# A new opening for the first token group, with a held weight queue and no block construct

**Trace summary.** The page is one execution under the profiler, slowest core; times in us unless marked ns, Lnnn a source line. Parts: engine busy times, 40 slices in busy tenths (PEclk is TensorE's granted clock), DMA queues, the critical chain, the costliest instruction groups (busy, mean ns, idle before and its releaser), DMA issues.

```text
span 318.7 us, 3985 instructions; the slowest of 8 cores (317.8 to 318.7 us)
## 1 busy us (share of the span) xinstructions
PE 313.9 (99%) x1427; PEld 261.4 (82%) x1427; DVE 199.7 (63%) x295; ACT 171.1 (54%) x279; POOL 197.6 (62%) x180
## 2 busy tenths in 40 slices
PE   8999999999999999999999999999999999999996
PEld 6898888888888888888888888888888888888885
DVE  4749987999455947795215785687423574775022
ACT  2699988665524697428114479544602459832100
POOL 3759999999943497356921189654870338747310
PEclk9999999999999999999999999999999999999999
DMA  6999131500115060400024042050025000000002
GB/s 182 310 293 344 61 97 39 176 24 0 66 70 130 2 194 4 119 15 0 35 99 132 2 127 71 0 134 1 1 88 169 8 1 2 0 0 0 2 33 99
DMA packets 11475, 24.92 MB, mean 78 GB/s; under 512 B 1216, under 2 KB 1472, under 8 KB 10944
## 3 DMA queue, kind: packets, MB, share of 16 engines
q1 hardware_dynamic: 11456, 24.67, 24.9%
HBM read 20.46 MB, written 4.21 MB: 77 GB/s over the span
## 4 chain that ended last, share of the span: by engine, by line
PE 98%; DVE 0%; ACT 0%; issue 0%
PE psum L964 30%; PE psum L963 30%; PE psum L965 30%; PE psum L985 4%; PE psum L970 2%; PE psum L979 1%; PE psum L1052 0%; PE psum L1051 0%; PE psum L1050 0%; ACT pair_hi L444 0%; DVE ka_hi L809 0%; DVE res L932 0%
## 5 line engine op out<-in xcount | busy, mean ns | idle before, releaser
L963 PE MATMUL psum<-pair_hi,w_hi 128*128 128x512 f32 x304 | 118.3, 389 | 0.0
L964 PE MATMUL psum<-pair_lo,w_hi 128*128 128x512 f32 x304 | 118.3, 389 | 0.0
L965 PE MATMUL psum<-pair_hi,w_lo 128*128 128x512 f32 x304 | 118.3, 389 | 0.0
L963 PEld LDWEIGHTS psum<-pair_hi,w_hi 128*128 128x128 f32 x304 | 57.1, 188 | 12.1 <-POOL pair_lo L276 0.2
L965 PEld LDWEIGHTS psum<-pair_hi,w_lo 128*128 128x128 f32 x304 | 57.1, 188 | 11.9
L964 PEld LDWEIGHTS psum<-pair_lo,w_hi 128*128 128x128 f32 x304 | 57.1, 188 | 11.7
L523 ACT ACTIVATE ex<-psum,vecs 128x512 f32<-128x512 f32 x32 | 24.8, 774 | 55.1 <-PE psum L965 55.1
L276 POOL TENSOR_TENSOR pair_lo<-pair_raw,pair_hi 128x512 fp32r<-128x512 f32 x32 | 41.3, 1313 | 7.7 <-ACT pair_hi L444 7.7
L775 DVE TENSOR_TENSOR_SCAN y_raw<-ones,carry,psum 128x512 f32<-128x512 f32 x32 | 39.2, 1268 | 0.6
L755 DVE SCALAR_TENSOR_TENSOR pair_raw<-xn,vecs,psum 128x512 f32<-128x512 f32 x32 | 23.6, 744 | 20.0 <-ACT psum L469 9.3
L324 POOL TENSOR_TENSOR y_raw<-y_raw,qq 128x512 f32<-128x512 f32 x16 | 21.0, 1314 | 20.4 <-DVE qq L782 19.4
(11 more groups left out here) (78 smaller groups left out, 491.1 us busy)
## 6 DMA issues: line engine op xcount, KB each, us to landing
res<-x_tok SPq DMA_DIRECT2D x16, 256.0 KB, 4.6
res<-x_t SPq DMA_DIRECT2D x4, 1024.0 KB, 5.7
out_t<-res SPq DMA_DIRECT2D x15, 256.0 KB, 2.1
w_raw<-weights SPq DMA_DIRECT2D x3, 1024.0 KB, 12.8
w_raw<-weights SPq DMA_DIRECT2D x2, 1536.0 KB, 21.1
xn<-x_t SPq DMA_DIRECT2D x6, 512.0 KB, 6.2
rows<-stat_rows SPq DMA_DIRECT2D x3, 512.0 KB, 5.0
w_raw<-weights SPq DMA_DIRECT2D x4, 256.0 KB, 5.9
```

The costliest lines, as they stand in the source:

```text
L963: pe.matmul(to, w_hi[:, n, c], hi[:, c], start=(c == 0), stop=False)
L964: pe.matmul(to, w_hi[:, n, c], lo[:, c], start=False, stop=False)
L965: return pe.matmul(to, w_lo[:, n, c], hi[:, c], start=False, stop=(c == CB - 1))
```

**Old kernel.**

- measured time: 320.86 us
- profiled execution, its span (core 6, the slowest): 318.7 us
- spans of the eight cores: 317.8 to 318.7 us
- granted TensorE clock: 0.999 to 1.000 on every core
- PE busy: 313.9 us (99%)
- DVE, ACT, POOL busy: 199.7, 171.1, 197.6 us
- chain that ended last: PE 98%

**Task.**

```python
xn = layernorm(x)                                  # x: (8, 2048, 512) f32
q, k, v = split(xn @ Wqkv.T + bqkv)                # 16 heads of 32
q, k = elu(q * scale) + 1, elu(k * scale) + 1
y = q * cumsum(k * v) / clip(sum_d(q * cumsum(k)), 1e-3)
attn = y @ Wproj.T + bproj
prev = xn shifted by one token, zeros first
r = sigmoid((mu_r * xn + (1 - mu_r) * prev) @ W_r.T)
kk = relu((mu_k * xn + (1 - mu_k) * prev) @ W_k.T) ** 2
out = x + attn + r * (kk @ W_v.T)
```

**Change tried.**

- SyncE issues token tiles 0 and 1 and weight block 0, and then waits until block 0 has landed. Then come block 1, tiles 2 and 3, blocks 2 and 3, the vectors, and the rest.
- The value on which the filler matmuls run is one column (a memset of 128 x 1 in place of 128 x 512), read through a broadcast. Their first run of 12 stays; the three that stood around the transposes become one behind them.
- The epsilon is added by the aggregation of the moments, as a third record of statistics with count 0, and no longer by an instruction on VectorE.
- Tile 1 is normalised and transposed in two halves of two chunks. Its PSUM range is moved, so that the halves lie in two banks. VectorE rounds the first half of its high part and ScalarE the second.
- GpSimd makes the low part of block 0 in two halves. TensorE starts job 0 when tile 0 and the first half of tile 1 are rounded, and runs its low x high pass directly behind high x high.
- On ScalarE the copies of tiles 0 and 1 come ahead of the rounding of block 2.
- `nc.Block()` is gone: the five engine programs are plain functions, called in turn.

```diff
--- before.py
+++ after.py
@@ -102,7 +102,7 @@
         rest = sb("rest", [P, 2 * CB])
         ones = sb("ones", [P, 1])
         minus_half = sb("minus_half", [P, TILES])
-        stats = sb("stats", [P, TILES, 6])
+        stats = sb("stats", [P, TILES, 9])
         mean_rstd = sb("mean_rstd", [P, HEAD])
         mean_rstd_T = sb("mean_rstd_T", [P, HEAD])
         carry = sb("carry", [P, CB, 2])
...
@@ -180,7 +180,12 @@
 
         def x_T(t):
 
-            return psum[:, FIRST + t].rearrange("p (c k) -> p c k", k=P)
+            start = (FIRST + t) * G + (HALF if t == 1 else 0)
+            return psum[:].rearrange("p b g -> p (b g)")[:, start:start + G].rearrange("p (c k) -> p c k", k=P)
+
+
+        PIECES = [(0, 0, CB), (1, 0, CB // 2), (1, CB // 2, CB), (2, 0, CB), (3, 0, CB)]
+        FIRST_PIECES = 3
 
         def tile_of(x, t):
             return x[:, :, t * P:(t + 1) * P]
@@ -204,10 +209,7 @@
         def w_batch(n):
             return [b for b, (first, end) in enumerate(W_BATCHES) if first <= n < end][0]
 
-        block = ctx.enter_context(nc.Block())
-
-        @block.sync
-        def _(sp):
+        def sync_program(sp):
             def load_tile(g, t):
                 sp.dma_start(res[:, t], tok_rows[g][:, t]).then_inc(tok_loaded[t], 16)
 
@@ -215,7 +217,7 @@
                 if g > 1:
                     sp.wait_ge(out_stored, 16 * CB * (g - 1))
                 elif g == 1:
-                    sp.wait_ge(tile_T, TILES)
+                    sp.wait_ge(tile_T, len(PIECES))
                 for t in range(TILES):
                     load_tile(g, t)
 
@@ -229,12 +231,14 @@
             load_tile(0, 0)
             load_tile(0, 1)
             load_weights(0)
+
+            sp.wait_ge(w_loaded[0], 16)
             load_weights(1)
             load_tile(0, 2)
+            load_tile(0, 3)
             load_weights(2)
-            load_tile(0, 3)
+            load_weights(3)
             sp.dma_start(vecs[:], vectors).then_inc(vec_loaded, 16)
-            load_weights(3)
             for b in range(4, len(W_BATCHES)):
                 load_weights(b)
 
@@ -270,14 +274,19 @@
                 sp.dma_start(out_t[LAST][CB - 1][:, half], res[:, CB - 1, half]).then_inc(out_stored, 16)
             sp.wait_ge(out_stored, 16 * (CB * GROUPS + 1))
 
-        @block.gpsimd
-        def _(pool):
+        def gpsimd_program(pool):
             def minus_hi(lo, whole, hi):
                 return pool.tensor_tensor(lo, whole, hi.bitcast(F32), ALU.subtract)
 
             def w_low(n):
                 pool.wait_ge(w_hi_ready, n + 1)
                 minus_hi(w_lo[:, n], w_raw[:, n], w_hi[:, n]).then_inc(w_lo_pool, 1)
+
+            def w0_low_by_halves():
+                pool.wait_ge(w_hi_ready, 1)
+                for c, done in ((0, w0_lo_first), (CB // 2, w_lo_pool)):
+                    half = slice(c, c + CB // 2)
+                    minus_hi(w_lo[:, 0, half], w_raw[:, 0, half], w_hi[:, 0, half]).then_inc(done, 1)
 
             def tile_inverse(t):
                 pool.wait_ge(tile_var, t + 1)
@@ -340,17 +349,19 @@
             pool.memset(minus_half[:], -0.5)
             pool.memset(ones[:], 1.0)
             pool.memset(carry[:], 0.0)
+            pool.memset(stats[:, :, 6:8], 0.0)
+            pool.memset(stats[:, :, 8:9], C * LN_EPS)
             pool.memset(mean_rstd[:], 0.0).then_inc(consts_ready, 1)
             pool.memset(xn[:, :, PAD - 1:PAD], 0.0).then_inc(edge_done, 1)
             pool.wait_ge(consts_ready, 1)
             tile_inverse(0)
             tile_inverse(1)
-            pool.wait_ge(tile_norm, 2)
-            w_low(0)
+            pool.wait_ge(tile_norm, FIRST_PIECES)
+            w0_low_by_halves()
             w_low(1)
             tile_inverse(2)
             tile_inverse(3)
-            pool.wait_ge(tile_norm, TILES)
+            pool.wait_ge(tile_norm, len(PIECES))
             for n in range(2, 6):
                 w_low(n)
             for c in range(CB):
...
@@ -494,8 +504,9 @@
                 round_hi(hi[:, c], body(c)).then_inc(xs_hi_done, 1)
 
             def tile_high(t):
-                act.wait_ge(tile_T, t + 1)
-                round_hi(tile_of(s_pair(0)[0], t), x_T(t)).then_inc(xs_hi_done, 1)
+                act.wait_ge(tile_T, t + 1 if t == 0 else t + 2)
+                c = CB // 2 if t == 1 else 0
+                round_hi(tile_of(s_pair(0)[0], t)[:, c:], x_T(t)[:, c:]).then_inc(xs_hi_done, 1)
 
             def tile_copy(t):
                 act.wait_ge(xs_lo_done, t + 1)
@@ -549,9 +560,9 @@
             tile_high(0)
             tile_high(1)
             w_high(1)
-            w_high(2)
             tile_copy(0)
             tile_copy(1)
+            w_high(2)
             w_high(3)
             tile_high(2)
             tile_high(3)
@@ -684,35 +695,39 @@
                     for c in range(CB):
                         xs_high(g + 1, c)
 
-        @block.vector
-        def _(dve):
+        def vector_program(dve):
             def tile_stats(g, t):
                 dve.wait_ge(tok_loaded[t], 16 * (g + 1))
-                dve.bn_stats(stats[:, t], res[:, t]).then_inc(stats_done, 1)
+                dve.bn_stats(stats[:, t, 0:6], res[:, t]).then_inc(stats_done, 1)
 
             def aggregate(g, t):
                 dve.wait_ge(stats_done, TILES * g + t + 1)
+
                 to = mean_rstd[:, 0:2 * TILES].rearrange("p (s t) -> p t s", t=TILES)[:, t]
                 return dve.bn_aggr(to, stats[:, t])
 
-            def tile_epsilon(t):
-                dve.wait_ge(tile_mean, t + 1)
-                dve.tensor_scalar(rstd_col[:, t:t + 1], rstd_col[:, t:t + 1], LN_EPS, None, ALU.add).then_inc(tile_var, 1)
-
-            def tile_normalise(t):
+            def normalise_piece(n):
+                t, first, end = PIECES[n]
+                x = res[:, t, first * P:end * P]
                 dve.wait_ge(tile_rstd, t + 1)
-                dve.tensor_scalar(res[:, t], res[:, t], mean_rstd[:, t:t + 1], mean_rstd[:, TILES + t:TILES + t + 1],
+                dve.tensor_scalar(x, x, mean_rstd[:, t:t + 1], mean_rstd[:, TILES + t:TILES + t + 1],
                                   ALU.subtract, ALU.mult).then_inc(tile_norm, 1)
+
+            def tile1_high_first():
+                dve.wait_ge(tile_T, 2)
+                dve.tensor_copy(tile_of(s_pair(0)[0], 1)[:, 0:CB // 2], x_T(1)[:, 0:CB // 2]).then_inc(tile1_hi_first, 1)
 
             def tile_low(t):
                 hi, lo = s_pair(0)
+                if t == 1:
+                    dve.wait_ge(tile1_hi_first, 1)
                 dve.wait_ge(xs_hi_done, t + 1)
                 dve.tensor_tensor(tile_of(lo, t), x_T(t), tile_of(hi, t).bitcast(F32), ALU.subtract).then_inc(xs_lo_done, 1)
 
             def row_stats(g, t):
 
                 if t == 0 and g == 1:
-                    dve.wait_ge(tile_norm, TILES)
+                    dve.wait_ge(tile_norm, len(PIECES))
                 elif t == 0:
                     dve.wait_ge(stat_T, g - 1)
                 tile_stats(g, t)
@@ -720,9 +735,7 @@
                     aggregate(g, t - 1)
 
             def row_variance(g):
-                aggregate(g, TILES - 1).then_inc(mean_done, 1)
-                dve.wait_ge(mean_done, g)
-                dve.tensor_scalar(rstd_col, rstd_col, LN_EPS, None, ALU.add).then_inc(var_done, 1)
+                aggregate(g, TILES - 1).then_inc(var_done, 1)
 
             def stats_transpose(g):
 
@@ -806,26 +819,26 @@
                 dve.wait_ge(mm["p"], CB * g + e + 1)
                 dve.scalar_tensor_tensor(res[:, e], bank(g, "p", e), vec(VEC_PROJ, e), res[:, e], ALU.add, ALU.add).then_inc(res_done, 1)
 
-            dve.memset(ka_hi[:, 0].bitcast(F32), 1.0).then_inc(ramp_ready, 1)
+            dve.memset(ka_hi[:, 0, 0:1].bitcast(F32), 1.0).then_inc(ramp_ready, 1)
             dve.wait_ge(consts_ready, 1)
             def tile_moments(t):
                 tile_stats(0, t)
-                aggregate(0, t).then_inc(tile_mean, 1)
-                tile_epsilon(t)
+                aggregate(0, t).then_inc(tile_var, 1)
 
             tile_moments(0)
             tile_moments(1)
-            tile_normalise(0)
-            tile_normalise(1)
+            for n in range(FIRST_PIECES):
+                normalise_piece(n)
+            tile1_high_first()
             tile_low(0)
             tile_low(1)
             tile_moments(2)
             tile_moments(3)
-            tile_normalise(2)
+            normalise_piece(3)
             dve.wait_ge(vec_loaded, 16)
             dve.tensor_scalar(rest[:], vecs[:, VEC_MU_R * CB:(VEC_MU_K + 1) * CB], -1.0, 1.0, ALU.mult, ALU.add)
             dve.tensor_scalar(vecs[:, 0:2 * CB], vecs[:, 0:2 * CB], scale_b, None, ALU.mult).then_inc(vec_ready, 1)
-            tile_normalise(3)
+            normalise_piece(4)
             tile_low(2)
             tile_low(3)
             dve.wait_ge(vec_ready, 1)
...
@@ -965,17 +977,21 @@
```

(57 more changed lines are left out.)

**Predicted.** The prediction took TensorE to bound the kernel: 320.86 us, less 1.4 for the sooner first matmul, plus 0.4 of new stalls, less 0.4 for the block construct, 319.46 us. It predicted 319.4 us, range 318.3 to 320.5 us.

**Outcome.** New time over old: 1.0107, so slower.

The changed kernel takes 324.5 us (median of 6 runs, 323.31 to 325.42), where the kernel before took 321.02 us beside it (median of 6): the ratio is 1.0107, with a 95% interval of 1.0082 to 1.0131. It is slower by about 3.5 us. In some executions of any kernel here the cores of a die run at a granted clock of about 0.82 to 0.93 over much of the span and take 340 to 370 us; the ratios leave those executions out, and the medians hold them unless a text says otherwise, which moves a median by 0.2 us at most.

A forecast was written before the change was run, and what follows sets the result against it.

The forecast's parts named there:

- The time is the start of TensorE's first real matmul plus its work plus new stalls: Whole kernel: TensorE, 98% of the chain, bounds it; only the first real matmul's start at 9.15 us and new stalls change.
- ScalarE's wait for block 0 sets the start: Opening: ScalarE waits 4.80 us for weight block 0, rounds it until 7.45 us, and only then rounds tiles 0 and 1.
- Alone in flight, block 0 would land near 5.5 us: Load queue: weight block 0, no longer sharing the DMA engines with loads behind it, was to land near 5.5 us.
- The first real matmul would start 1.4 us sooner: TensorE's opening: the token chain then sets the start, near 7.7 us in place of 9.15 us, a gain of 1.4 us.
- New stalls would cost 0.4 us: TensorE after the opening: blocks 1 to 3 and tiles 2 and 3 issued some 3 us later, costing 0.4 us.
- The missing block construct would give 0.4 us: Both ends of the kernel: branches and a closing barrier go away, a gain of 0.4 us by estimate.
- The way to the other side: Opening: block 0 no earlier, TensorE stands 1.5 us for blocks 1 and 3, about 321.6 us; slower was given 0.05.

**Why the prediction was wrong.**

A gain of about 1.5 us was forecast (319.4 us), and the kernel became about 3.5 us slower (324.5 us). The measured outcome has one main cause: SyncE's wait for weight block 0. With that wait taken out of the changed kernel, and nothing else, it took 320.33 us and no longer 324.5 us; with that wait put alone into the kernel before, it took 325.03 and 325.57 us (322.93 us in an earlier single execution) and no longer 320.6 us.

- **The time is the start of TensorE's first real matmul plus its work plus new stalls.** Right as to the path, but the work in between was not left alone. From job 4 on the changed kernel takes as long as the one before, within a microsecond, so all of the loss lies ahead of it: job 4 began at 20.9 to 21.8 us before and at 23.5 to 27.4 us after. Within that, the work from job 2 to job 4 took 12.11 us on the slowest core in place of 9.54 us, because its clock was lower.
- **ScalarE's wait for block 0 sets the start.** Wrong, and the sooner start rests on it. ScalarE did wait 4.80 us for the block, but it had rounded it by 7.45 us, and on seven of the eight cores of the kernel before the rounding of tile 1, which released the first real matmul, was held up last by TensorE's transposes of that tile. On the slowest core the chain to the first real matmul runs through the 12 filler matmuls (until 6.95 us) and the transposes, and not through block 0 at all. So a sooner block 0 had next to nothing to give there.
- **Alone in flight, block 0 would land near 5.5 us.** Wrong. Its rounding began at 6.2 to 6.7 us on the eight cores, where it had been 5.9 to 7.3 us before, and the mean of the eight did not move (6.47 against 6.45 us); with the wait alone put into the kernel before it was 6.21 us. What was issued behind it had held it back by little, if at all. The prediction took a wait that shows in the trace (4.80 us) and laid it on sharing, without a row that showed sharing.
- **The first real matmul would start 1.4 us sooner.** The direction was right, for another reason than the one given, and the size too large: it started at 7.8 to 8.2 us in place of 8.5 to 9.3 us, about 0.9 us sooner. With the hold taken out it started at 7.8 to 8.1 us on five of the six cores that did not wait for block 0. So the other parts of the new opening bring it (halves of tile 1, fillers, epsilon), and it was not tested which.
- **New stalls would cost 0.4 us.** This is the term that was mis-sized most. On the slowest core TensorE stood 0.37 us for block 1 and 3.31 us for block 2. The prediction looked at block 3, which had come late before, and shifted it alone. But the hold delays the whole set of loads behind it. Block 2 was issued 4.6 us later than before, where the prediction had some 3 us, and its rounding ended 5.1 us later, and about 2 us of slack did not cover that. The DMA engines were empty from about 6.0 to 7.4 us, and the core moved 1.3 MB less from 5 to 15 us. With the hold released at tile 0's landing, about 2.4 us sooner, the kernel took 320.28 us (0.9982, 0.9971 to 0.9993 of the kernel before), so it is the length of the hold that costs, and not a wait on SyncE as such.
- **The clock was no term of the sum.** It should have been. After the long stall the granted clock fell to 0.50 (1.2 GHz) from 15 to 20 us on the slowest core, where eight matmuls took 1.88 us in place of 0.97 us, and job 4 began 2.6 us later than the late start of job 2 explains. On three more cores, with stalls of 2.65 to 3.46 us, the clock was 0.66 from 15 to 20 us and the stretch from job 2 to job 4 took 11.04 to 11.13 us. The cores that kept a clock of 1.000 ended at 321.0 and 321.2 us, and those whose clock had fallen at 321.0 to 323.8 us, the four with the low clock behind job 2 at 322.1 us or more. With 12 filler matmuls in the stall every core of the profiled execution kept its clock and took 9.47 to 9.61 us from job 2 to job 4; the slowest ended at 322.0 us, and the kernel took 323.42 us, although the fillers themselves held up job 2 by up to 1.9 us. So of the slowest core's 5.1 us (323.8 against 318.7 us) about half came with the lower clock and the rest is the lateness itself. The Trainium skill, "TensorE: Matmul & The Clock Gate", section "HAM oscillation — how this bites in real kernels", describes this pattern, a wait for a DMA that lets the array's clock drop to half rate before the next burst; this trace agrees, with 3.31 us of waiting and 0.50 behind it.
- **The missing block construct would give 0.4 us.** Right in kind, too small, and no row stood behind the number: taken out of the kernel before by itself, it gave 0.76 us (0.9973, 0.9957 to 0.9990). It did nothing for the first load, which is issued at 0.74 us with or without it.
- **The way to the other side was named and then given too little weight.** It read that the hold brings block 0 no earlier and that the late issue stalls TensorE by 1.5 us, for blocks 1 and 3, which makes 321.6 us. The mechanism is what happened; the block that was missed most was block 2, the stalls were 3.7 us, and the clock came on top.

One more thing holds back the new opening. Without the hold, the changed kernel (320.33 us) is no faster than the old one that merely lost its block construct (319.89 us), though on most cores job 4 begins up to 1.2 us sooner. Part of that is given back at about 56 us, where TensorE waits 0.2 to 0.7 us on every core for GpSimd's low part of the second group, a wait that the kernel before does not have. Part goes to cores on which block 0 lands late (8.19 and 10.69 us in one execution). Why it landed so late there was not settled. With the shorter hold none of the nine executions that count had such a core, which is too few to say that the hold prevents it.

The Trainium skill, "DMA: Bandwidth & Descriptors", section "Specifications", gives a first-byte latency of about 0.6 us for loads issued by SyncE. The trace is near it and somewhat longer: the first issue after the hold ends at 6.64 us and bytes move at about 7.4 us, some 0.75 us later.

**What to carry to other kernels.**

Before holding a load queue for the sake of the load in front, look for two rows: one that shows the front load being slowed by those behind it, and one that shows its landing as the last thing that the first real work waited for. Here there was neither, and the hold only emptied the queue. Its price is how much later the loads behind are issued (4.6 us for block 2), less the slack that each had (about 2 us), and it falls on everything behind. When a stall of TensorE is put into a sum, add what the clock costs after it (here 2.6 us behind a stall of 3.31 us), and ask which of the other engines can still follow if TensorE gets ahead.

**What the runs showed of the hardware.**

- A stall of 3.31 us on TensorE was followed by a granted clock of 0.50 over the next 5 us on the slowest core. Five of the other seven cores had a stretch of 5 us at 0.66, behind stalls of 1.25 to 3.46 us, while two cores with stalls of up to 1.15 and 1.50 us kept 1.00. With 12 filler matmuls in the stall no core of the profiled execution fell.
- The rounding of the first 256 KB weight load began at 5.0 to 7.4 us on most cores however many loads stood behind it, and on single cores at 8.19 and 10.69 us.
- Taking away the block construct was worth 0.76 us, some 0.2 us of it outside the profiled span.
